# Second attention: four batches at a time on 32-row products, scores also computed transposed

## The diff under test

Four batches (one per 32-row group) are processed together. The masks per head are now four for keys and four for queries, shared by the batches, in place of sixteen for keys; the upper half of the columns is masked by GpSimd. Each batch has three units of 128 by 128 per head (the part above the diagonal is no longer computed). Each unit is computed twice: by query for the maxima alone, and by key ("turned"), with minus the maximum added by short bf16 products, so that the exponential leaves the probabilities as the values' product needs them. The division moves behind the values' product: a product with ones gives the denominators, and ScalarE inverts them by Ln and Exp. Two batches' scores of the next set and two batches' turned scores of this one form a mixed set in a ring of five banks. In the first attention, the PReLU of the values moves from GpSimd to ScalarE and VectorE, and four of the six PReLUs take two ScalarE and one VectorE operations.

```diff
-            for h in range(2):
-                pool.wait_ge(s["L1 biased"], 5 + h)
-                nc.gpsimd.tensor_scalar(out1, biased, 0.0, W("L1_aa"), ALU.min, ALU.mult)
-                nc.gpsimd.tensor_scalar(positive, biased, 0.0, None, ALU.max).then_inc(s["pool step"], 1)
...
+            for i, rotated in ((1, 3), (0, 4)):
+                pool.wait_ge(s["L2 rotated"], rotated)
+                for h in range(HEADS):
+                    nc.gpsimd.tensor_scalar(by_head[:, i, h, HALF:N], qk[:, i, HALF:N], W("head_of_row")[:, h:h + 1], None, ALU.mult)\
+                        .then_inc(s["L2 heads late"], 1)
...
+            def masks2(part, units, mask):
+
+                for unit in units:
+                    if unit >= RING2:
+                        drained, count = DRAINED2[unit - RING2]
+                        pe.wait_ge(s[drained], count)
+                    if unit == 4:
+                        pe.wait_ge(s["L2 rotated"], 4)
+                    if part != 1:
+                        nc.tensor.matmul(ps[:, bank2(unit), :], CB("identb"), CB(mask).unsqueeze(1).to_broadcast([P, HEADS, P]),
+                                         start=True, stop=False, skip_group_check=True)
+
+            def scores2(j, part, g):
+
+                (qt, kt), rows = PARTS2[part], slice(C * g, C * (g + 1))
+                nc.tensor.matmul(ps[:, bank2(unit_s2(j, part, g)), :], q2[rows, j, qt * P:(qt + 1) * P], kh[rows, :, j, kt * P:(kt + 1) * P],
+                                 start=(part == 1), stop=True, skip_group_check=True).then_inc(s["L2 scores"], 1)
+
+            def turned_scores2(j, part, g):
+
+                (qt, kt), rows = PARTS2[part], slice(C * g, C * (g + 1))
+                nc.tensor.matmul(ps[:, bank2(unit_t2(j, part, g)), :], k2[rows, j, kt * P:(kt + 1) * P], qh[rows, :, j, qt * P:(qt + 1) * P],
+                                 start=(part == 1), stop=False, skip_group_check=True)
+
+            def offsets2(j, part, batches):
+
+                pe.wait_ge(s["offsets"], J + j + 1)
+                qt = PARTS2[part][0]
+                for h in range(HEADS):
+                    for g in batches:
+                        rows, i = slice(C * g, C * (g + 1)), qt * HEADS + h
+                        mm = nc.tensor.matmul(ps[:, bank2(unit_t2(j, part, g)), h * P:(h + 1) * P],
+                                              CB("own_row")[rows, i:i + 1].to_broadcast([C, P]), offset2[rows, :],
+                                              start=False, stop=(h == HEADS - 1), skip_group_check=True)
...
+            def values2(j, part, batches):
...
+                for bank, weights2, done in ((4 if last else 6, None, s["den"]), (3 if last else 5, vt, s["pv"])):
+                    for g in batches:
+                        for h in range(HEADS):
+                            c0 = g % 2 * T + qt * P
+                            mm = nc.tensor.matmul(ps[C * h:C * h + C, bank, c0:c0 + P],
+                                                  W("ones32") if weights2 is None else weights2[:, j * TT + kt, C * g:C * g + C],
+                                                  prob2[:, G * part + g, h * P:(h + 1) * P],
+                                                  start=(part == 0 and g == batches[0]), stop=(part == 2), skip_group_check=True)
...
+            def mixed2(j, i):
...
+                masks2(part, [unit_s2(j + 1, part, g) for g in s_batches], "mask_above")
+                masks2(part, [unit_t2(j, part, g) for g in t_batches], "mask_below")
+                for g in s_batches:
+                    scores2(j + 1, part, g)
+                for g in t_batches:
+                    turned_scores2(j, part, g)
+                offsets2(j, part, t_batches)
...
+            for j in range(J - 1):
+                max_rows2(j)
+                mixed2(j, 0)
+                if j > 0:
+                    values2(j - 1, 2, (0, 1))
+                mixed2(j, 1)
+                mixed2(j, 2)
+                values2(j, 0, (2, 3))
+                values2(j, 1, (2, 3))
+                if j > 0:
+                    out2(j - 1)
+                mixed2(j, 3)
+                values2(j, 2, (2, 3))
+                mixed2(j, 4)
+                mixed2(j, 5)
+                values2(j, 0, (0, 1))
+                values2(j, 1, (0, 1))
...
+            def exp2(j, part, g):
+                act.wait_ge(s["L2 scores T"], count_t2(j, part, g) + 1)
+                if j > 0 and part == 0:
+                    act.wait_ge(s["pv"], J + 2 * j - (g // 2))
+                nc.scalar.activation(prob2[:, G * part + g, :], ps[:, bank2(unit_t2(j, part, g)), :], ACT.Exp, scale=HD ** -0.5)\
+                    .then_inc(s["L2 exp"], 1)
...
+            def max2_of(j, part, g):
+                dve.wait_ge(s["L2 scores"], count_s2(j, part, g) + 1)
+                nc.vector.reduce_max(max2[:, part, g, :], ps[:, bank2(unit_s2(j, part, g)), :].rearrange("p (h k) -> p h k", h=HEADS), AX)\
+                    .then_inc(s["L2 max"], 1)
...
+            rotate(0, 1, 0, 2, 3)
+            rotate(1, 0, 0, 4, 0)
+            rotate(2, 1, 1, 6, 7)
+            for g in range(G):
+                max2_of(0, 0, g)
+            rotate(3, 0, 1, 1, 5)
+            for part in (1, 2):
+                for g in range(G):
+                    max2_of(0, part, g)
```

More of the change, by code:

```diff
@@ L212, in hybrid_block, with count_s2, count_t2, unit_s2 @@
         qrs = at(N)
-        kz = at(G * HEADS, J, T)
-        by_query = at(3, HALF)
-        softmax = at(3, 4, HEADS)
+        by_head = at(2, HEADS, N)
+        prob2 = at(3 * G, HALF)
+        max2 = at(3, G, HEADS)
+        max_copies = at(P)
+        high2 = at(P // 2).bitcast(BF16)
+        offset2 = at(P // 2).bitcast(BF16)
+        RING2 = 5
+        PARTS2 = ((0, 0), (1, 0), (1, 1))
+        def count_s2(j, part, g):
+            if j == 0:
+                return G * part + g
+            return 3 * G * j + 6 * (g // 2) + 2 * part + g % 2
+        def count_t2(j, part, g):
+            if j == J - 1:
+                return 3 * G * j + G * part + ORDER_T.index(g)
+            return 3 * G * j + 6 * (1 - g // 2) + 2 * part + g % 2
+        def unit_s2(j, part, g):
+            if j == 0:
+                return G * part + g
+            return 3 * G + 6 * G * (j - 1) + G * (3 * (g // 2) + part) + g % 2
+        def unit_t2(j, part, g):
+            if j == J - 1:
+                return 3 * G + 6 * G * j + G * part + ORDER_T.index(g)
+            return 3 * G + 6 * G * j + G * (3 * (1 - g // 2) + part) + 2 + g % 2
+        def bank2(unit):
+            return (unit + 2) % RING2
+        DRAINED2 = {unit_s2(j, part, g): ("L2 max", count_s2(j, part, g) + 1) for j in range(J) for part in range(3) for g in range(G)}
+        DRAINED2.update({unit_t2(j, part, g): ("L2 exp", count_t2(j, part, g) + 1)
+                         for j in range(J) for part in range(3) for g in range(G)})
+        assert sorted(DRAINED2) == list(range(6 * B))
         nm = W("L1_waT").bitcast(BF16).rearrange("p (a b) -> p a b", a=2)
@@ L665, in max_rows1 @@
                                               W("neg_ident"), start=True, stop=True, skip_group_check=True)
-                mm.then_inc(s["L1 max rows"], 1)
+                mm.then_inc(s["max rows"], 1)
             def offsets1(j):
-                pe.wait_ge(s["L1 offsets"], j + 1)
+                pe.wait_ge(s["offsets"], j + 1)
                 for g in ORDER_T:
@@ L691, in values1 @@
                                               start=(kt == 0), stop=(kt == TT - 1), skip_group_check=True)
-                mm.then_inc(s["L1 den"] if part else s["L1 pv"], 1)
+                mm.then_inc(s["den"] if part else s["pv"], 1)
             def turn_values1(h):
-                pe.wait_ge(s["L1 values"], h + 1)
+                pe.wait_ge(s["L1 prelu"], 6 if h else 3)
                 if h == 1:
@@ L744, in _ @@
             pe.wait_ge(s["L2 weights"], 1)
[L745 to L754, removed]
@@ L755, in _ @@
-            mm.then_inc(s["L2 proj"], 1)
-            pe.wait_ge(s["consts loaded"], 16)
-            pe.wait_ge(s["L2 values by token"], 1)
[L758 to L813, removed]
@@ new lines, in _ @@
+            for h, to in enumerate(((2, 3, 4, 0), (6, 7, 1, 5))):
+                pe.wait_ge(s["normalised"], 3 + h)
+                for bank, w in zip(to, (wqkv[:, 1, :], wrot[:, 1, :], wqkv[:, 0, :], wrot[:, 0, :])):
+                    mm = nc.tensor.matmul(ps[:, bank, :], w, halves(xn)[h], start=True, stop=True)
+                    if bank in (3, 0, 7, 5):
+                        mm.then_inc(s["L2 proj"], 1)
+            q2, k2 = (qk[:, i, :].rearrange("p (j t) -> p j t", j=J) for i in range(2))
@@ new lines, in _ @@
+            qh, kh = (by_head[:, i].rearrange("p h (j t) -> p h j t", j=J) for i in range(2))
+            def masks2(part, units, mask):
[8 more added lines that the diff above has]
```

(165 more changed lines are left out.)

144 lines of the change are left out of this document (43 added, 101 removed).

## What the kernel has to compute

```python
q = proj(wq, lora_A_q, lora_B_q).reshape(B, S, N_HEADS, HEAD_DIM)   # HEAD_DIM = 8
k = proj(wk, lora_A_k, lora_B_k).reshape(B, S, N_HEADS, HEAD_DIM)
v = proj(wv, lora_A_v, lora_B_v).reshape(B, S, N_HEADS, HEAD_DIM)
q = _rope(q, cos, sin).transpose(0, 2, 1, 3)
k = _rope(k, cos, sin).transpose(0, 2, 1, 3)
v = v.transpose(0, 2, 1, 3)
scores = jnp.einsum('bhqd,bhkd->bhqk', q, k) * INV_SQRT_HD
causal = jnp.triu(jnp.ones((S, S), dtype=bool), k=1)
scores = jnp.where(causal[None, None], -jnp.inf, scores)
attn = jax.nn.softmax(scores, axis=-1)
out = jnp.einsum('bhqk,bhkd->bhqd', attn, v)
out = out.transpose(0, 2, 1, 3).reshape(B, S, DIM)
return out @ wo.T
```

## Baseline

| what | value |
|---|---|
| median of 3 runs | 677.87 us |
| profiled execution | 674.66 us, span 672.8 us |
| busy in the span: PE, DVE, ACT, POOL | 490.6, 290.6, 311.8, 15.9 us |
| 240 to 260 us (second attention, steady) | PE 18.89, DVE 16.78, ACT 15.03 us busy of 20.00, granted clock 1.00 |
| 160 to 180 us (first attention) | PE 16.41, DVE 11.80, ACT 8.18, POOL 9.84 us busy of 20.00, granted clock 0.83 |
| chain in 163.11 to 173.13 us | six GpSimd operations of the values' PReLU, one behind the other |

### Its profile

The page is one execution under the profiler, slowest core; times in us unless marked ns, Lnnn a source line. Parts: engine busy times, 40 slices in busy tenths (PEclk is TensorE's granted clock), DMA queues, the critical chain, the costliest instruction groups (busy, mean ns, idle before and its releaser), DMA issues.

```text
span 672.8 us, 11027 instructions
## 1 busy us (share of the span) xinstructions
PE 490.6 (73%) x4118; PEld 264.9 (39%) x4122; DVE 290.6 (43%) x714; ACT 311.8 (46%) x1041; POOL 15.9 (2%) x15
## 2 busy tenths in 40 slices
PE   5566666668876899999846666666578899899534
PEld 3222222224433676666323333333323554355211
DVE  1322222226527788888450000000037895577543
ACT  3333333334445777777423333333365455745411
POOL 0000000002200000000000000000030000000000
PEclk9555555558799899999965555555587999989976
DMA  5000000000000000000000000000031110000000
GB/s 198 1 1 1 1 0 1 1 0 1 2 1 0 1 1 1 1 2 1 0 1 0 1 0 1 1 0 1 0 68 38 38 25 2 1 1 2 1 11 33
DMA packets 8383, 7.49 MB, mean 11 GB/s; under 512 B 3202, under 2 KB 8066, under 8 KB 8196
## 3 DMA queue, kind: packets, MB, share of 16 engines
q1 hardware_dynamic: 8324, 6.70, 3.3%
HBM read 4.99 MB, written 0.52 MB: 8 GB/s over the span
## 4 chain that ended last, share of the span: by engine, by line
PE 62%; ACT 16%; DVE 11%; issue 7%; POOL 1%; DMA 1%; SPq 1%; DVEq 1%; ACTq 0%
PE ps L374 17%; ACT arena L395 11%; PE ps L332 4%; PE ps L341 4%; PE ps L998 2%; PE ps L791 2%; PE ps L961 2%; PE ps L774 2%; PE ps L778 2%; PE ps L350 2%; PE ps L977 2%; DVE arena L1571 2%; PE ps L965 2%; PE ps L805 2%; DVE arena L1580 2%
## 5 line engine op out<-in xcount | busy, mean ns | idle before, releaser
L374 PE MATMUL ps<-arena,wsb 16*16 16x16 f32 (+1 forms) x1024 | 131.3, 206 | 103.8 <-ACT arena L395 102.9
L395 ACT ACTIVATE arena<-ps 16x16 f32<-16x16 f32 (+1 forms) x512 | 96.0, 188 | 183.6 <-PE ps L374 183.6
L374 PEld LDWEIGHTS ps<-arena,wsb 16*16 16x16 f32 (+1 forms) x1024 | 76.5, 118 | 192.5 <-ACT arena L395 184.6
L1236 ACT ACTIVATE arena<-ps,arena 128x128 f32<-128x128 f32 (+1 forms) x128 | 52.3, 417 | 29.0 <-DVE arena L1572 28.9
L404 DVE TENSOR_TENSOR X<-X,ps 128x128 f32<-128x128 f32 x8 | 2.3, 288 | 137.5 <-PE ps L341 137.5
L1344 ACT ACTIVATE arena<-ps 128x512 f32<-128x512 f32 x72 | 40.9, 595 | 28.2 <-PE ps L965 25.8
L1720 DVE TENSOR_TENSOR arena<-arena,ps 128x512 f32<-128x512 f32 x64 | 42.0, 682 | 18.9 <-ACT arena L1344 15.1
L1571 DVE TENSOR_REDUCE arena<-ps 128x2 f32<-128x512 f32 (+1 forms) x48 | 33.0, 688 | 16.3 <-PE ps L774 8.8
L791 PE MATMUL ps<-wsb,arena 128*128 128x128 f32 x192 | 30.8, 284 | 11.6 <-DVE arena L1580 11.5
L778 PE MATMUL ps<-arena 128*128 128x256 f32 x128 | 35.1, 398 | 0.0
L1580 DVE TENSOR_TENSOR arena<-arena 128x512 f32<-128x512 f32 x48 | 33.2, 692 | 1.6
(11 more groups left out here) (287 smaller groups left out, 771.3 us busy)
## 6 DMA issues: line engine op xcount, KB each, us to landing
wsb<-weights SPq DMA_DIRECT2D x1, 2061.5 KB, 9.2
arena<-w SPq DMA_DIRECT2D x20, 64.0 KB
arena<-xn SPq DMA_DIRECT2D x9, 128.0 KB, 2.6
wsb<-weights SPq DMA_DIRECT2D x1, 549.5 KB, 4.4
X<-x SPq DMA_DIRECT2D x1, 512.0 KB, 3.5
out<-arena SPq DMA_DIRECT2D x2, 256.0 KB, 2.3
arena<-w_biases SPq DMA_DIRECT2D x20, 17.0 KB
csb<-consts SPq DMA_DIRECT2D x1, 128.0 KB, 9.1
```

The lines of the kernel that those rows point to most:

```text
L374: nc.tensor.matmul(step_columns(k, rows, r), w_state, states[0:rows, :, :, t].rearrange("p g j -> p (g j)"), start=False, stop=True, skip_ ...
L395: nc.scalar.activation(states[0:rows, :, :, t + 1].rearrange("p g j -> p (g j)"), step_columns(t // STEP_BANK, rows, t % STEP_BANK), func) ...
L1236: ins = nc.scalar.activation(by_query[:, u % 3, h * width:(h + 1) * width], ps[:, u % 3, h * width:(h + 1) * width], ACT.Exp, bias=softmax ...
```

## On the chip

Faster: a run takes 4.4% less time than it did.

The new kernel takes 647.39 us (median of 4 runs, 644.34 to 653.77), against 678.17 us of the kernel before beside it; the ratio is 0.956 [0.9487, 0.9632]. The profiled execution took 644.34 us, span 642.5 us.

The account below looks back on a forecast made before the run. TensorE and its round trips were taken to bound the second attention. It was to end near 300 us instead of 328, 28 us less; with 3 us from the first attention, 31 us less: 647 us, range 635 to 661.

Parts of the forecast that it names:

- The bound: Second attention before the change: TensorE and its round trips bound it, TensorE 94% busy in the steady part.
- Side by side: Second attention's scores: four 32-row products of four batches run at once, 0.9 us for four units' scores.
- strongest counter-case: Second attention: 512-column products don't overlap, 96 at 0.85 us add 61 us, for 708 us; any slowdown was given 0.04.
- The round of four batches: Second attention's main loop: 18.2 us of work plus 2 us of waits per four batches, against 26.4 us before.
- Scores: Second attention, per four batches: 24 units at 0.9 us for four, 5.4 us.
- The offsets: Second attention, per four batches: the products that add minus the maximum take 3 us.
- The waits for banks: Second attention: with five banks TensorE waits for maxima and exponentials between some sets, 2 us per four batches.
- The last round: End of the second attention: 18 us, with its chain of denominators, inverse and output.
- The start: Second attention before its main loop: not much shorter, scores begin near 205 us and the main loop near 220 us.
- the three rounds: Second attention's main loop: three rounds of four batches take 60 us, before the last.
- The first attention: First attention: the 10 us GpSimd chain goes, VectorE's own queue then binds, 3 us less.
- The late head masks on GpSimd: GpSimd's late masks: some 12 us of work, needed only 15 us after they start.

## Looking back

### Why the prediction was right in its time and where a step missed

**The main cause.** The second attention went from 128.3 to 105.9 us, 22.4 of the 30.3 us between the two profiled executions, because the change relieved two bounds together that lay close to each other: TensorE's queue, some 6.0 us per batch, and a loop of some 6.5 us from a unit's scores over VectorE's maximum and ScalarE's exponentials and copies back to TensorE. In the kernel before a batch took 6.60 us. With three of four transposes left out, it still took 6.53 us; with the division left out, 6.49 us, and in both the chain that ended last ran through that loop. With the division out and the exponentials cut to one per unit it took 6.01 us, TensorE busy throughout; with the transposes cut as well, 5.36 us. The change does both: no transposes, copies and divisions by unit, and products of 32 rows for four batches side by side. It takes 20.47 us for four batches, 5.12 us each. A second trace of the new kernel had 108.0 us for this attention, a gain of 20.3 us. How the gain divides between the single parts of the change was not measured, but the side-by-side products are needed for it: with the scores of all four batches on one row group the second attention took 227.5 us.

**The bound: right, but not told apart.** The prediction named TensorE and its round trips as the bound, with TensorE busy 94% of the time, and did not say which of the two was the longer. The loop was, by 0.5 us per batch. The 94% did not mean that time follows TensorE's work: taking nine of twelve transposes per batch out brought it to 83% and saved nothing in the stage.

**Side by side: right.** It was forecast that 512-column products of four row groups overlap, four in 0.9 us, and as the strongest counter-case that they don't, for 708 us. They took 1.05 us, so that mechanism held and the term was 0.15 us short; the row that it was read from, eight products of 256 columns, has 1.36 us for the same number of columns. With all of them put on one row group they took 3.74 us at full clock. The Trainium skill says in TensorEngine Tiling (Array Packing), Key Properties, that different tiles can load and multiply in parallel. The traces agree, by the 1.05 us against 3.74 us.

**The round of four batches: right in sum, wrong in its terms.** Forecast were 18.2 us of work and 2 us of waits, measured 20.47 us at full clock. Scores cost 6.3 us and not 5.4 (six sets of four at 1.05 us). The offsets, the short products that add minus the maximum, cost at most 1.6 us behind the scores and not 3 (six times 0.27). Masks took 3.5 and values and denominators some 5.7 us as forecast, the output product and the turned maxima 0.85 us. The waits for banks are the rest, some 2.5 us. That both masks and waits count shows with the mask products left out: half a round went from 10.17 to 9.03 us, 1.1 us less for 1.7 us of masks. The last round, forecast at 18 us, took 17.8 us (283.53 to 301.34).

**The start, and with it the size of the gain in the stage: missed.** Forecast were the first scores some 5 us and the main loop some 20 us after the first projection (205 and 220 us against the old start at 199.7 us). The first scores came 7.7 us after it and the main loop 25.5 us. The projection of the values by token waited 4.8 us (until 209.06 us) for the last rotation, which stood in VectorE's queue behind the first four maxima. By then the granted clock was 0.50, and the projection took 3.78 us, twice the 1.90 us that as many products of this shape take later in the same trace at full clock. Behind it the other eight maxima followed in two sets of 2.5 us, the second after the first, and TensorE stood idle for 3.0 us before the main loop. So the start was 5.2 us too short, and the three rounds, forecast at 60 us, took 62.6 us. The stage gained 22.4 us and not 28 us. The miss is 5.6 us and not 7.6 us because the forecast's own terms, 220 and 60 and 18, add up to 298 us and were put at 300.

**Why the time still came out: luck.** Forecast were 28 us from the second attention and 3 us from the first, 31 us; the profiled executions differ by 30.3 us. The 5.6 us that the second attention fell short were made up by terms that the forecast didn't have: 0.9 us from the projections that start on the first half, 0.6 us before both attentions, and 3.6 us from unchanged code behind them. No change earned these 3.6 us: the same kernel traced again had 344.1 us there, against 344.8 us before the change. The forecast end of the stage, near 300 us, fits the measured 301.34 us only because the stage began 4.3 us earlier than before. Whoever reads the 300 us as the clock of the new kernel has the 3 us of the first attention in it already, and then they were added a second time. By either reading the terms were off by far more than the 0.4 us between 647 and 647.39 us.

**The first attention: right.** Forecast were 3 us less, because GpSimd's chain goes and VectorE's own queue then binds; measured were 2.8 us, and the new chain runs through VectorE for most of 160.7 to 168.9 us. With GpSimd's PReLU put back the stage took 37.4 us instead of 34.7 us, with six GpSimd operations in the chain from 163.0 to 173.0 us. The whole kernel then took 649.06 us instead of 647.39 us, which the spread of the runs doesn't separate. The late head masks on GpSimd took 12.35 us in 200 to 220 us and held nothing up in the chain.

### What to carry to other kernels

A busy share of 94% doesn't say that an engine's work sets the pace: a loop through other engines can be just as long, and then a cut on either side alone gives little: here nothing for nine transposes, and 8.8 us for the same nine once the loop was short. Add up both before you price a change, and prefer one that shortens both. When a forecast is made stage by stage, give each stage as a length from its own start, and carry a shift of the start as a term of its own, so that it can't be counted twice.

### What the runs showed of the hardware that was not expected

TensorE's granted clock fell while it was busy without a gap. With all scores on the first row group it was busy in 40.00 of 40 us (260 to 300) at a clock of 0.66, and at 0.50 in the stretch before with 38.09 of 40 us; four scores took 7.1 us at 1.2 GHz and 3.74 us at 2.4 GHz. Once it rose, to 0.96 in 263.5 to 267.2 us, behind 5.4 us of values' products and masks; it was 0.50 again from 267.2 us, behind four scores on one row group, and TensorE had no gap in all this time. It rose again near 291, 315 and 339 us, each time behind a train of values' products. With the same products spread over four row groups it was busy in 18.54 of 20 us (240 to 260) at a clock of 1.00. The Trainium skill, in TensorE: Matmul & The Clock Gate, Part 1, ties the clock to how busy TensorE has been recently. In this run that didn't hold for busy time as the profile counts it: the same number of products on a single row group got less clock at 40.00 of 40 us busy than on four row groups at 18.54 of 20 us.

The new kernel's time varies more, 644.34 to 653.77 us, than the first runs of the kernel before, 677.34 to 678.67 us, but later runs of the kernel before lay between 673.45 and 681.45 us. In two traces of the new kernel the granted clock in 220 to 230 us was 0.83 and 0.50, and the second attention took 105.9 and 108.0 us. What sets this moment of the clock wasn't settled.
